# The first self-attention of a decoder pair starts from x sent transposed with the key weights; positions are counted on GpSimd

### What is the reference?

```python
def _forward(x, mem, swq, sbq, swk, sbk, swv, sbv, ...):
    mask = (j <= i) & (i - j < W)
    bias = slopes[:, None, None] * (j - i)
    sa = _mha(x, x, swq, sbq, swk, sbk, swv, sbv, swo, sbo, mask, bias)
    x = _layernorm(x + sa, g1, be1)
    ca = _mha(x, mem, cwq, ..., None, None)
    x = _layernorm(x + ca, g2, be2)
    ff = gelu(x @ w1 + b1) @ w2 + b2
    return _layernorm(x + ff, g3, be3)

def _mha(qx, kx, wq, bq, wk, bk, wv, bv, wo, bo, mask, bias):
    q, k, v = qx @ wq + bq, kx @ wk + bk, kx @ wv + bv      # heads apart
    s = q @ k.T / sqrt(DH) + bias
    return softmax(where(mask, s, -1e9)) @ v @ wo + bo
```

### What does the change do?

Before the launch, x is transposed on the host and put beside 64 columns of zeros and the key weights in one tensor, `first`. Query and value weights and the 31 columns form a second one, `second`. On the device:

- SP issues first, marks, cin, cross, x, and from there on as before. ACT's queue issues second and ident. The transfers of early, cols and place are gone.
- `x_pad` is a slice of first, and the DVE instruction that cleared its padding is gone. So are the two transposes (L498) and ACT's copy (L629). KA waits for first, QA and VA for second as well, and CTB for ident beside cin. `+6` of warm-up becomes `+8`.
- GpSimd writes `place` with an iota of 256 columns ahead of everything else in its program, and DVE waits for that in place of a transfer.

```diff
-XTA@0+6 KA@0 QA@1 VZC VA@2 CN CTB@5 XA0.0@34 ...
+KA@0+8 QA@1 VZC VA@2 CN CTB@5 XA0.0@34 ...
...
+        first, second = sb("first", [P, PAD + LQ + P]), sb("second", [P, 2 * P + 31])
+        x_pad = first[:, 0:PAD + LQ]
+        cols = second[:, 2 * P:]
+        w_self = [second[:, 0:P], first[:, PAD + LQ:], second[:, P:2 * P]]
...
         def _(sp):
-            sp.dma_start(x[0][:, :, :], a["x"].rearrange("(t p) d -> p t d", p=P)).then_inc(x_loaded, 16)
-            sp.dma_start(ident[:, :], a["c_ident"]).then_inc(ident_loaded, 16)
-            sp.dma_start(early[:, :], a["early"]).then_inc(early_loaded, 16)
+            sp.dma_start(first[:, :], a["first"]).then_inc(first_loaded, 16)
             sp.dma_start(marks[:, :], a["c_marks"]).then_inc(marks_loaded, 16)
             sp.dma_start(cin[:, :, :], a["ctx"].rearrange("(t p) d -> p t d", p=P)).then_inc(ctx_loaded, 16)
             sp.dma_start(cross[:, 0:3 * P], a["cross"]).then_inc(cross_loaded, 16)
+            sp.dma_start(x[0][:, :, :], a["x"].rearrange("(t p) d -> p t d", p=P)).then_inc(x_loaded, 16)
...
-                elif name == "XT" and s == "A":
-                    pe.wait_ge(x_loaded, 16)
-                    pe.wait_ge(ident_loaded, 16)
-                    for tile in range(QT):
-                        mm = nc.tensor.transpose(dst[:, tile * P:(tile + 1) * P], x[0][:, tile, :], ident[:, :])
...
                     if s == "B":
                         pe.wait_ge(ctx_loaded, 16)
+                        pe.wait_ge(ident_loaded, 16)
...
                     if s == "A":
-                        pe.wait_ge(early_loaded, 16)
+                        pe.wait_ge(first_loaded, 16)
+                        if name != "K":
+                            pe.wait_ge(cols_loaded, 16)
...
-            act.dma_start(cols[:, :], a["cols"]).then_inc(cols_loaded, 16)
-            act.dma_start(place[:, :], a["c_place"].to_broadcast([P, LQ])).then_inc(place_loaded, 16)
+            act.dma_start(second[:, :], a["second"]).then_inc(cols_loaded, 16)
+            act.dma_start(ident[:, :], a["c_ident"]).then_inc(ident_loaded, 16)
...
-            nc.vector.memset(x_pad[:, 0:PAD], 0.0).then_inc(pad_set, 1)
...
-                dve.wait_ge(place_loaded, 16)
+                dve.wait_ge(place_set, 1)
...
+            nc.gpsimd.iota(place[:, :], [[1, LQ]], base=-(LQ // 2), channel_multiplier=0,
+                           allow_small_or_imprecise_dtypes=True).then_inc(place_set, 1)
             values_ones(0)
...
+    batched["first"] = np.stack([np.concatenate([np.zeros((P, PAD), np.float32), own.T, swk], 1)
+                                 for own in batched["x"]])
```

More of the change, by code:

```diff
@@ L63 @@
 ORDER = """
-XTA@0+6 KA@0 QA@1 VZC VA@2 CN CTB@5 XA0.0@34 XA0.1@01 WFB XA1.1@56 KB@2 MA0@1 XA1.0@34 SA0.0@56 SA0.1@01 PA0.0 PA0.1
+KA@0+8 QA@1 VZC VA@2 CN CTB@5 XA0.0@34 XA0.1@01 WFB XA1.1@56 KB@2 MA0@1 XA1.0@34 SA0.0@56 SA0.1@01 PA0.0 PA0.1
 LWC MA1@6 PA0.2 PA0.3 HB@0 RA0 BO@6 DA0@0 SA1.0@12 WA0@0 SA1.1@45 PA1.0 OA0@0 CTC@6 PA1.1 PA1.2 NA0 PA1.3 RA1
@@ L184, in one_batch @@
         cin, cn = sb("cin", [P, CT_N, D]), sb("cn", [P, CT_N, D])
-        x_pad = sb("x_pad", [P, PAD + LQ])
+        first, second = sb("first", [P, PAD + LQ + P]), sb("second", [P, 2 * P + 31])
+        x_pad = first[:, 0:PAD + LQ]
         xT = [sb(f"xT{t}", [P, P]) for t in range(QT)]
@@ L207, in one_batch @@
         ident, marks = sb("ident", [P, P]), sb("marks", [P, 3 * P], BF16)
-        early, place = sb("early", [P, 3 * P]), sb("place", [P, LQ])
+        place = sb("place", [P, LQ])
         cross, feed = sb("cross", [P, 9 * P]), sb("feed", [P, 2 * FF])
-        cols = sb("cols", [P, 31])
-        w_self = early[:, :].rearrange("p (i n) -> p i n", n=P)
+        cols = second[:, 2 * P:]
+        w_self = [second[:, 0:P], first[:, PAD + LQ:], second[:, P:2 * P]]
         identb, band, first_band = (marks[:, i * P:(i + 1) * P] for i in range(3))
@@ L231, in one_batch @@
         res_bias = sb("res_bias", [P, 2, D])
-        w_of = {"A": [w_self[:, i, :] for i in range(3)], "B": [w_fold[:, :], w_cross[:, 1, :], w_cross[:, 2, :]],
+        w_of = {"A": w_self, "B": [w_fold[:, :], w_cross[:, 1, :], w_cross[:, 2, :]],
                 "C": [w_last[:, i, :] for i in range(3)]}
         kd = {s: nc.dram_tensor(f"k_parts_{s}", [P, NG, KEYS[s]], BF16).ap() for s in "BC"}
-        x_loaded, ident_loaded, cols_loaded, place_loaded = (sem("x_loaded"), sem("ident_loaded"), sem("cols_loaded"),
-                                                             sem("place_loaded"))
-        early_loaded, marks_loaded, sel_loaded = sem("early_loaded"), sem("marks_loaded"), sem("sel_loaded")
+        x_loaded, ident_loaded, cols_loaded, place_set = (sem("x_loaded"), sem("ident_loaded"), sem("cols_loaded"),
+                                                          sem("place_set"))
+        first_loaded, marks_loaded, sel_loaded = sem("first_loaded"), sem("marks_loaded"), sem("sel_loaded")
         ctx_loaded, cross_loaded, last_loaded = sem("ctx_loaded"), sem("cross_loaded"), sem("last_loaded")
@@ L246, in one_batch @@
         mask_stacked = sem("mask_stacked")
-        half_set, zero_set, pad_set, mparts_set = sem("half_set"), sem("zero_set"), sem("pad_set"), sem("mparts_set")
+        half_set, zero_set, mparts_set = sem("half_set"), sem("zero_set"), sem("mparts_set")
         k_pad_set, idle_set, mz_set = sem("k_pad_set"), sem("idle_set"), sem("mz_set")
@@ L519, in fill @@
                         pe.wait_ge(w_last_made, 3)
-                    source = ("XT", s, t, 0) if name == "Q" or s == "A" else ("CT", s, None, 0)
-                    pe.wait_ge(act_emptied, ACT_AT[source] + 1)
+                    if s != "A":
+                        source = ("XT", s, t, 0) if name == "Q" else ("CT", s, None, 0)
+                        pe.wait_ge(act_emptied, ACT_AT[source] + 1)
                     if name == "Q":
@@ L528, in fill @@
                     else:
-                        if s == "A":
-                            pe.wait_ge(pad_set, 1)
                         for c in range(4):
@@ L627, in empty @@
                 if name == "XT":
-                    if s == "A":
-                        ins = nc.scalar.copy(x_pad[:, PAD:], src[:, 0:LQ])
-                    else:
-                        ins = nc.scalar.copy(xT[t][:, :], src[:, 0:P])
+                    ins = nc.scalar.copy(xT[t][:, :], src[:, 0:P])
                 elif name == "CT":
@@ L1104 @@
     batched = {"x": given.pop("x"), "ctx": given.pop("ctx_1024"), "mask": given.pop("mask_BxS2_bf1")}
+    swk = given["L0_xattn_swk"]
+    batched["first"] = np.stack([np.concatenate([np.zeros((P, PAD), np.float32), own.T, swk], 1)
+                                 for own in batched["x"]])
     swq, swk, swv, cwq, cwk, cwv, lwq, lwk, lwv = take(
@@ L1111 @@
     gains = [given[f"L0_xattn_{n}"].reshape(P, 1) for n in ("be1", "be2", "g1", "g2")]
-    given["cols"] = np.concatenate(slot_columns(sbq, sbk) + [heads_by_halves(cbq).reshape(P, 1), b1,
+    given["second"] = np.concatenate([swq, swv] + slot_columns(sbq, sbk) + [heads_by_halves(cbq).reshape(P, 1), b1,
                                                              heads_by_halves(cbk).reshape(P, 1), g_q, g_c,
@@ L1115 @@
                                                              by_columns(cbv).reshape(P, 1), one_rows_column()] + gains, 1)
-    given["early"] = np.concatenate([swq, swk, swv], 1)
     given["cross"] = np.concatenate([heads_by_halves(cwq), heads_by_halves(cwk), cwv], 1)
```

1 line of the change is left out of this document (removed).

### What did one profiled run look like?

One profiled execution on the slowest core, in us unless ns is written; L12 is line 12 of the kernel. 1 busy time (PEld: TensorE's weight loads), 2 busy tenths in 40 slices (PEclk: granted clock), 3 DMA queues, 4 the chain that ended last, 5 costly groups with the idle time before them and its releaser, 6 DMA issues.

```text
span 124.9 us, 4028 instructions; the slowest of 8 cores (121.1 to 124.9 us)
## 1 busy us (share of the span) xinstructions
PE 99.7 (80%) x1662; PEld 66.9 (54%) x1662; DVE 74.9 (60%) x154; ACT 67.7 (54%) x111; POOL 48.2 (39%) x131
## 2 busy tenths in 40 slices
PE   6449999799288979689999689866849889886960
PEld 2038667687147265366667467435616546564830
DVE  5069986051315379994787534679757489962052
ACT  4107213517122555896859994353673596899400
POOL 8995266932400493363221503043333215411011
PEclk9999999999955599977999999999975699999996
DMA  2799503347600052900000000000000000000001
GB/s 70 172 251 299 231 7 131 126 129 198 188 5 8 0 195 85 223 11 0 5 0 5 0 0 5 0 0 0 5 0 0 0 0 5 0 8 5 0 0 42
DMA packets 6033, 7.52 MB, mean 60 GB/s; under 512 B 688, under 2 KB 5440, under 8 KB 5952
## 3 DMA queue, kind: packets, MB, share of 16 engines
q1 hardware_dynamic: 5552, 6.47, 18.6%
q0 software_dynamic: 176, 0.66, 1.3%
q10 hardware_dynamic: 288, 0.15, 0.6%
HBM read 5.55 MB, written 1.70 MB: 58 GB/s over the span
## 4 chain that ended last, share of the span: by engine, by line
PE 60%; ACT 11%; issue 9%; DVE 8%; DMA 5%; POOL 4%; SPq 1%; POOLq 1%; DVEq 0%
PE pv L478 12%; ACT probs L670 6%; PE ps L384 6%; PE ps L456 5%; DMA early<-in_early_dram 5%; PE ps L554 5%; PE ps L437 3%; PE ps L412 3%; PE ps L527 3%; PE ps L533 3%; DVE negmax L738 3%; PE ps L524 2%; PE ps L567 2%; POOL rs L963 2%; PE ps L592 2%
## 5 line engine op out<-in xcount | busy, mean ns | idle before, releaser
L738 DVE TENSOR_REDUCE negmax<-ps 128x2 f32<-128x1024 f32 (+1 forms) x39 | 38.3, 1029 | 7.4 <-PE ps L384 7.1
L670 ACT ACTIVATE probs<-ps 128x1024 f32<-128x1024 f32 x36 | 35.5, 1025 | 12.5 <-PE ps L456 7.2
L478 PE MATMUL pv<-probs,vp 128*32 128x128 f32 (+1 forms) x640 | 21.4, 280 | 3.6 <-issue 3.6
L478 PEld LDWEIGHTS pv<-probs,vp 128*32 128x32 f32 x640 | 16.6, 116 | 6.8 <-issue 5.2
L963 POOL TENSOR_TENSOR rs<-ms,minushalf 128x1 f32<-128x1 f32 x10 | 5.7, 569 | 33.2 <-DVE ms L791 23.3
L384 PE MATMUL ps<-kstC,qst 64*128 64x512 bf16 x32 | 6.6, 426 | 4.0 <-ACT probs L670 2.0
L667 ACT ACTIVATE qst<-ps,cols 128x512 bf16<-128x512 f32 x8 | 5.5, 689 | 7.7 <-PE ps L554 7.7
L554 PE MATMUL ps<-qs,sel 128*128 128x128 bf16 x96 | 8.0, 243 | 0.6 <-DVE qs L765 0.6
L362 PE MATMUL ps<-idle 128*128 128x512 bf16 x18 | 7.5, 491 | 1.0 <-DVE idle L698 1.0
L554 PEld LDWEIGHTS ps<-qs,sel 128*128 128x128 bf16 x96 | 6.8, 110 | 1.8 <-DVE qr L761 0.9
L948 POOL TENSOR_SCALAR mcap<-negmax 128x4 f32<-128x4 f32 x8 | 1.8, 224 | 14.8 <-DVE negmax L738 14.8
(11 more groups left out here) (147 smaller groups left out, 176.2 us busy)
## 6 DMA issues: line engine op xcount, KB each, us to landing
sel<-in_c_sel_dram SPq DMA_DIRECT2D x1, 768.0 KB, 10.2
kstB<-k_parts_B SPq DMA_DIRECT2D x4, 192.0 KB, 4.4
kstC<-k_parts_C SPq DMA_DIRECT2D x4, 192.0 KB, 3.8
rows<-in_vectors_dram POOLq DMA_DIRECT2D x1, 640.0 KB, 8.6
feed<-in_feed_dram SPq DMA_DIRECT2D x1, 512.0 KB, 6.2
cross<-in_last_dram SPq DMA_DIRECT2D x1, 384.0 KB, 7.9
k_parts_B<-ksB SPq DMA_DIRECT2D x1, 384.0 KB, 2.6
k_parts_C<-ksC SPq DMA_DIRECT2D x1, 384.0 KB, 2.6
```

The lines of the kernel that those rows point to most:

```text
L478: mm = nc.tensor.matmul(pv[32 * j:32 * j + 32, t, dst:dst + n], vp[i][:, 2 * t + c if s == "A" else c, 4 * quad + j, :], probs[t][:, src:s ...
L670: ins = nc.scalar.activation(probs[t][:, n * 1024:(n + 1) * 1024].rearrange("p (g n) -> p g n", g=2), src, ACT.Exp, scale=SCALE)
L738: return nc.vector.tensor_reduce(dst[..., n:n + 1], src, AX.X, ALU.max, negate=True)
```

### How long did it take before?

| what | value |
|---|---|
| time, three runs | 125.31, 127.18 and 128.5 us (median 127.18) |
| profiled execution | span 124.9 us on its slowest core, core 1 (from the first to the last instruction) |
| spans of all 8 cores | 121.1 to 124.9 us |
| busy share PE, DVE, ACT, POOL | 80%, 60%, 54%, 39% |
| chain of work that ended last | PE 60%, ACT 11%, issue 9%, DVE 8%, DMA 5%, POOL 4% |

### Faster or slower?

The kernel now needs 3.1% less time.

| | before | changed |
|---|---|---|
| median | 126.66 us (5 runs, 125.31 to 128.5) | 122.55 us (5 runs, 122.17 to 124.74) |
| ratio | | 0.969, interval 0.961 to 0.977 |
| profiled execution | span 124.9, slowest core 1 | span 122.9, slowest core 0 |
| spans of all cores | 121.1 to 124.9 | 115.5 to 122.9 |
| first maxima on DVE, 8 cores | 13.09 to 15.58, mean 14.08 | 10.95 on each |

The change makes the kernel 3.1% faster. On two other chips it ran again beside the kernel before, and by the medians it was 2.3 and 3.0 us faster there (after_again, after_ruler), where it is 4.1 here. Some executions are in a slower state, in which cores show a lower granted clock: medians take all executions, ratios and their intervals only those outside that state.

What follows compares the result with a forecast made beforehand. Bound: waiting for weights up to 8 us, then PE and DVE strings to the first maxima. Maxima at 11.6 plus a rest of 110.2 gave a 121.8 us span, 3.1 less; 127.18 - 3.1 = 124.1 us, range 122.2 to 126.7.

Steps and rivals of the forecast that it cites:

- First transfer, 4.8: Start of the kernel: first and second land at 4.8 us, with bounds of 3.7 and 7.0.
- K, Q, V by the old 3.75 us: PE's first matmuls behind the weights: K, Q and V take 3.75 us as before and end at 8.5.
- The rival with the shorter strings: Start on PE and DVE: both strings get shorter, first scores end near 9.9, gain 4.8, time 122.4 us; chance 17%.
- CTB waits for cin until 9.0: PE's context transposes: cin, issued third, still takes 7.3 us to land, so CTB starts at 9.0.
- One kplace held by the second vp, end at 7.8: DVE's start: POOL's memset to 6.4 us holds one kplace instruction, three more take about 0.45 each, ending at 7.8.
- mparts, kz, squares 3.6 us: DVE behind kplace: the three take 0.95, 1.45 and 1.21 us, so DVE is ready for maxima at 11.4.
- Which string decides: First maxima begin when both strings are ready: PE at 11.6 us, DVE at 11.4, so PE is later.
- The rest stays near 109 to 110 us: From the first maxima to the end: 109 to 110 us remain; the prediction is wrong if this grows over 111.
- The yardstick: Start of the first maxima: what it gains, the end gains, unless something later is tied to a fixed time.
- The iota costs nothing: GpSimd's start: the iota takes 0.6 us, ends at about 1.3, and place costs nothing on the path.
- The transfers came sooner: Judges the rival at the start that transfers come no sooner: first takes 6.26 us, gain 1.2, time 126.0; chance 18%.
- The give-back with an idle time tied to a fixed time: PE's idle 2.79 us before 34.64: if its end is tied to a fixed time, the result is 127.2; chance 12%.

Runs made afterwards that it cites:

- pool_waits: The changed kernel, but POOL waits for the fourth kplace instruction before it clears the second vp: 124.03 us, ratio to the kernel before 0.976.
- iota_only: The kernel before with place made by iota on GpSimd in place of its transfer, nothing else: 125.56 us against 126.72, ratio 0.990.
- place_also: The changed kernel with place's old transfer added between second and ident, into a tile not yet in use; iota kept: 130.0 us.
- no_iota: The changed kernel without its iota, place transferred again between second and ident on ACT's queue: 131.42 us against 126.72 before, ratio 1.042.
- dve_string: The changed kernel with POOL waiting for kplace, mparts cleared behind kz, and the context's squares behind the first maxima: 123.52 us, ratio 0.975.

### Why was the prediction right, and where it missed?

The forecast was 124.1 us, by the likeliest case; measured were 122.55, inside the range of 122.2 to 126.7 and under the forecast's own (123.0 to 125.3). The expected gain was 3.1 us. It is 4.1 between the medians of 126.66 and 122.55; of the 1.55 us between forecast and result, 0.5 are the median of before, which had been 127.18. The sum's span of 121.8 was carried to a time with 2.3 us; measured, a time is 1.7 to 1.9 over its longest span, which would have given 123.6. The mean start of the maxima fell by 3.13, and the mean spans by 2.6 and 3.0 on the two chips that have those of both. That the forecast came so near is in part luck: its PE string of 11.6 us was wrong in two terms, and stood by chance beside the 11.4 of the DVE string, which turned out to decide.

- **First transfer, 4.8: right.** K started at 4.36 to 4.91 on the cores. The bounds from x and early held it. Two more warm-up matmuls were not quite free: on cores 1, 2, 5 and 7 first had landed by 3.95 to 4.12, and K began at 4.37, with the end of the eighth.
- **K, Q, V by the old 3.75 us: mis-sized.** They took 2.25 us on core 1: K, Q and V 0.85, 0.51 and 0.89 from start to start, where it had been 1.20, 0.85 and 1.70. The slow form goes with idle time ahead of K: on core 1 of pool_waits, where first landed late and K began at 5.72, they took 3.57 again. The rival with the shorter strings priced a PE that stays busy from its warm-up on, but for the context's transposes alone.
- **CTB waits for cin until 9.0: wrong.** The step took cin's 7.3 us from the trace of before, "since the queues stay full until the context is in". They stay full (a DMA share of 0.90 to 1.03 from 5 to 10 us), and cin came sooner all the same: it took 3.8 to 6.5 us, and the transposes began at 6.3 to 8.2. The time from issue to landing moved with what stands beside and ahead of a transfer. Fifth in its queue and with place, cin had 5.9 to 8.8 us; fifth without place (iota_only) 5.9 to 6.9; third with place (place_also) 6.1 to 10.7. I had counted place as 128 KB at the rate of the others, and named it only as a point against a rival. In the kernel before its packets took 0.5 to 1.6 us of the 16 engines' time, not far from that; in place_also 1.0 to 3.5. This is the step that failed.
- **One kplace held by the second vp, end at 7.8: right in mechanism, 0.5 late.** It ended at 7.29, as the iota took 0.34 and not 0.6, and the three free instructions began 0.32 us apart where I gave each 0.45. pool_waits shows the cause. One reading of the old rows was short: the 2456 ns are more than the 1.83 us of the third vp, as POOL's issue of rows ahead of it held the instruction too.
- **mparts, kz, squares 3.6 us: right** (7.34 to 10.95 is 3.61).
- **Which string decides: turned round.** The sum had PE at 11.6 and DVE at 11.4. PE was ready for scores by 7.3 to 9.2, and on six cores waited for kz. The start came out 0.65 too late, and equal on all cores, as DVE hangs on POOL's fixed time. Two slips in this part of the text leave the sum alone: on core 1 of the kernel before PE was 0.27 us ahead of DVE (14.43 against 14.70), not behind it, and without the held instruction kplace would have ended 1.5 us earlier (6.3), not 1.4.
- **The rest stays near 109 to 110 us: nearly right on the mean (108.2, before 109.0), wrong as a spread.** It ran from 104.5 to 112.0. My own sign of a wrong prediction, a rest over 111, did occur on core 0 of the profiled execution. The yardstick holds for the mean of cores, not for each.
- **The iota costs nothing: right**: it ended at 1.2, and 9.6 was the point of loss. That it would be the part without which the rest makes the kernel 4.2% slower was in none of my cases.
- **The rivals.** The transfers came sooner. The shorter strings came half true (PE's, not DVE's), and the result lies near its 122.4. The give-back with an idle time tied to a fixed time fell as a whole: on core 1 the pause ended at 32.19 instead of 34.64, 2.45 earlier. But on core 0 it ended at 33.76 instead of 33.48, behind its half-clock stretch.

What stays open: what decides where the half-clock stretches fall, whether PE's pause is a wait for its instructions, why the shorter start counts for so much less once feed is held, and why the packets of the one-row transfer take up to 459 ns beside the packed transfers, on some cores, and 64 to 205 in the kernel before.

### What carries over to other kernels?

A small constant that is sent from one row to all partitions need not be small at the start of a kernel: beside other transfers than its old ones it filled the DMA engines' time and held back transfers that had nothing to do with it, so make it on the chip (0.34 us here) before you reorder the rest. Where two strings race to a point, look at what holds each before you shorten one, and on which engine's fixed program the held one hangs. When the cores' spans begin to differ by more than what you still save, judge by the mean over cores and executions, and look for what makes the later part slow: one wait that moved feed's 512 KB and the constants behind it was worth 4.7 us by the medians on one chip, the whole change to the start 3.0.

### What was not expected of the hardware?

- One row of 1 KB to 128 partitions took 5.3 to 8.0 us beside the packed transfers. On three cores of no_iota its packets took 352 to 459 ns each and the traffic was 144 to 163 GB/s at a DMA share of 0.84 to 1.02; in the kernel before they took 64 to 205, and seven of eight cores moved 237 to 253.
- Two kernels that differ by one such transfer, needed by nobody at the start, are 5.7 us apart (130.0 and 124.28).
- A PE pause in the middle of a run of like matmuls went from 1.94 to 0.29 us when feed's 512 KB and the constants behind it left the stretch. It ends 2.2 to 3.1 us behind the start of a 16 KB packet of instructions, and that packet comes later while the transfers run.
- A tensor_scalar on DVE that took 0.40 us was held for up to 2.78 us by POOL's issue of a transfer and the memset behind it.
- K, Q and V took 3.75 us behind 2.21 us of idle PE and 2.25 right behind the warm-up, at a granted clock of 1.00 in both; on core 4 of place_also the scores took 1.98 us at 1.00. So a granted clock of 1.00 does not by itself say that matmuls run at their shortest.
- Cores with the same program differed by 9.5 us of span in one execution of dve_string (112.4 to 121.9), and the difference goes with their time at half clock (7.4 and 24.7 us).
